# A graph layer with a mixture of experts: prologue, last stage and the order inside the gather loop

**Profile.** The page is one execution under the profiler, slowest core; times in us unless marked ns, Lnnn a source line. Parts: engine busy times, 40 slices in busy tenths (PEclk is TensorE's granted clock), DMA queues, the critical chain, the costliest instruction groups (busy, mean ns, idle before and its releaser), DMA issues.

```text
span 917.9 us, 15107 instructions
## 1 busy us (share of the span) xinstructions
PE 533.5 (58%) x4348; PEld 430.1 (47%) x4348; DVE 540.6 (59%) x1407; ACT 297.1 (32%) x699; POOL 621.3 (68%) x631
## 2 busy tenths in 40 slices
PE   0034444555555555566555655535699999999510
PEld 0022333334334443344444444324689999998410
DVE  6623356565556665645445455578467777775494
ACT  3501111112212111101100100110489988987522
POOL 6577777777777777777777777307577777776012
PEclk9995577666667576755666677655899999999955
DMA  7445465565555555544444444210233222224986
GB/s 190 139 143 158 149 182 166 176 200 178 174 169 171 172 169 167 151 132 127 128 126 125 127 133 125 79 45 1 71 101 94 89 89 82 75 80 104 211 150 85
DMA packets 64944, 120.09 MB, mean 131 GB/s; under 512 B 11568, under 2 KB 39392, under 8 KB 64893
## 3 DMA queue, kind: packets, MB, share of 16 engines
q0 software_dynamic: 29472, 72.56, 28.4%
q1 hardware_dynamic: 35272, 46.48, 17.8%
q10 hardware_dynamic: 148, 0.43, 0.2%
HBM read 100.21 MB, written 21.19 MB: 132 GB/s over the span
## 4 chain that ended last, share of the span: by engine, by line
POOL 44%; PE 21%; issue 15%; DMA 9%; DVE 7%; ACT 2%; ACTq 0%; POOLq 0%; SPq 0%; DVEq 0%
POOL arena L613 41%; PE PS L977 8%; PE PS L989 8%; DMA arena<-h_tab,arena 4%; DMA arena<-xh_tab,tok_of 2%; PE PS L965 1%; DMA W<-in_src 1%; PE PS L954 1%; ACT W L684 1%; DVE arena L1366 1%; DVE W L1362 1%; PE PS L857 1%; DVE W L1357 1%; PE PS L858 1%; DVE W L1350 1%
## 5 line engine op out<-in xcount | busy, mean ns | idle before, releaser
L613 POOL DMA_INDIRECT arena<-h_tab,arena x416 | 414.8, 997 | 136.5 <-issue 124.0
L857 PE MATMUL PS<-arena 128*128 128x257 f16 x416 | 150.3, 373 | 251.4 <-DMA arena<-h_tab,arena 249.6
L857 PEld LDWEIGHTS PS<-arena 128*128 128x128 f16 x416 | 53.1, 128 | 292.9 <-issue 204.2
L858 PE MATMUL PS<-arena 128*128 128x256 f16 x416 | 153.3, 379 | 0.0
L1140 DVE TENSOR_TENSOR AGG<-AGG,PS 128x384 f32 x52 | 28.9, 555 | 128.1 <-PE PS L864 122.5
L1099 DVE TENSOR_TENSOR arena<-iota,arena 128x512 f16<-128x512 f16 x104 | 71.1, 694 | 48.6 <-PE PS L858 41.9
L977 PE MATMUL PS<-arena,AGG 128*128 128x128 f16 x1536 | 98.6, 222 | 0.5 <-DVE AGG L1316 0.5
L728 ACT ACTIVATE arena<-PS 128x257 f32<-128x257 f32 x52 | 19.9, 383 | 242.0 <-PE PS L858 242.0
L989 PE MATMUL PS<-AGG,arena 128*128 128x256 f16 x768 | 95.8, 273 | 0.2 <-DVE arena L1327 0.2
L647 POOL DMA_INDIRECT z_tab<-arena,meta_of x64 | 71.4, 1115 | 31.4 <-issue 16.8
L641 POOL DMA_INDIRECT arena<-xh_tab,tok_of x64 | 75.7, 1182 | 23.1 <-ACT arena L798 11.3
(11 more groups left out here) (199 smaller groups left out, 942.0 us busy)
## 6 DMA issues: line engine op xcount, KB each, us to landing
W<-in_L_ffn_w SPq DMA_DIRECT2D x31, 512.0 KB, 4.2
arena<-h_tab,arena POOLq DMA_INDIRECT x416, 2.8
W<-z_tab SPq DMA_DIRECT2D x3, 1344.0 KB
arena<-h_tab SPq DMA_DIRECT2D x25, 125.0 KB
arena<-in_x SPq DMA_DIRECT2D x25, 125.0 KB
out<-arena SPq DMA_DIRECT2D x25, 125.0 KB
xh_tab<-arena SPq DMA_DIRECT2D x25, 125.0 KB
out<-W POOLq DMA_DIRECT2D x3, 672.0 KB, 6.9
```

Of the source, the lines that this page charges most:

```text
L613: g.indirect_dma_start(msg[:, s, u, 0:2 * D], None, h_tab[:, :], bass.IndirectOffsetOnAxis(ap=srcT[:, t:t + 1], axis=0)).then_inc(gathered ...
L857: t.matmul(p, oh[:, h, u, :], msg[:, s, u, D:2 * D + 1], start=first, stop=False)
L858: return t.matmul(p[:, 0:D], oh[:, h, u, :], msg[:, s, u, 0:D], start=False, stop=last)
```

**Timings so far.**

| | us |
|---|---|
| median of 3 runs (lowest to highest) | 923.63 (920.44 to 928.41) |
| the profiled execution | 919.82 |
| its span, first to last instruction | 917.9 |
| POOL busy / DVE busy / PE busy | 621.3 / 540.6 / 533.5 |
| gathers L613, 416 of them, busy | 414.8 |

**Task.**

```python
h   = layernorm(x)
agg = segment_sum(h[src], dst); deg = counts of dst      # 53125 edges, sorted by dst
x1  = x + h @ W_self + (agg / max(deg, 1)) @ W_neigh + b
xt  = layernorm(x1)
top2 of xt @ gate_w + gate_b; softmax over the two
moe = sum over the 2 experts of weight * (relu(xt @ w1 + b1) @ w2 + b2)
y   = xt + moe
out = x1 + layernorm(y) * gamma + beta
```

**Change tried.** Prologue: DVE zeroes the first plane of `AGG` at the very start and ACT copies it to the second; the rows of chunks 3 and 4 are made by DVE (`rows`), so that their scales need six operations on POOL; POOL makes the scales of chunk 1 before it converts the edge rows; ACT's three copies of the turned edge lists, and DVE's `edge_flags`, come after the last chunk.

Loop: in pass i the node work is now `mean` and `turn_h` for block i-2, `x1_sum` and `x1_norm` for i-3, `xt_low`, `turn_xt` and `gate` for i-4. The add and turn of a pass's second row moved to the next pass. DVE's two weight splits stand together at the end of a pass. The last pass and the last three blocks are written out: inside `x1_norm(23)` DVE makes the last add and `mean(24)`, inside `x1_norm(24)` it makes `xt_low(23)` and `gate_out(22)`.

Last stage: groups of 2, 4, 6, 6, 4 and 3 blocks. The inverse root is made on POOL with a power (`row_scales`), DVE subtracts the mean and multiplies by gamma in one operation per block, ACT scales. The last group is done on DVE alone, root included, x1 is added there, and SP stores it with a plain DMA.

```diff
-TAIL = [4, 6, 6, 6, 3]
+TAIL = [2, 4, 6, 6, 4, 3]
...
+            node_scales(1)
             pool.wait_ge(src_loaded, 4 * DMA)
             g.tensor_copy(srowf, srow).then_inc(rows_ready, 1)
-            for c in range(1, NPRO):
+            for c in range(2, NPRO):
                 node_scales(c)
...
+            def row_scales(q):
...
+                link(g.tensor_scalar(t0, mv3[s][:, 0:n, 1], EPS, None, ALU.add))
+                link(g.tensor_tensor(y, t0, mhalf[0:BT, 0:n], ALU.pow))
+                link(g.tensor_tensor(t1, y, y, ALU.mult))
+                link(g.tensor_tensor(t1, t1, t0, ALU.mult))
+                link(g.tensor_scalar(t1, t1, -0.5, 1.5, ALU.mult, ALU.add))
+                g.tensor_tensor(y, y, t1, ALU.mult).then_inc(scales_made, 1)
...
+            for q in range(NT - 1):
+                row_scales(q)
+                if q >= 1:
+                    add_out(q - 1)
+            add_out(NT - 2)
...
+            act.wait_ge(plane_zeroed, 1)
+            a.activation(AGG[:, 1, :], AGG[:, 0, :], ACT.Copy).then_inc(agg_zeroed, 1)
...
+            def rows(c):
+                dve.wait_ge(x_stats, c + 1)
+                for b in range(PRO_AT[c], PRO_AT[c + 1]):
+                    ins = v.tensor_scalar(H[:, b, :], X[:, b, :], mv0[:, b, 0:1], rstd0[:, b:b + 1], ALU.subtract, ALU.mult)
+                ins.then_inc(h_rows, 1)
+
+            low(0)
+            low(1)
+            for c in range(PRO_ACT, NPRO):
+                rows(c)
+            for c in range(2, NPRO):
                 low(c)
...
+            edge_flags()
-            for k in range(KC):
-                v.memset(AGG[:, k, :], 0.0).then_inc(agg_zeroed, 1)
...
                     quad_onehots(2 * i + 1, 0, QR * i)
+                    if depth >= 1:
+                        add(i - 1, 1)
+                    if depth >= 4:
+                        xt_low(i - 4)
                     quad_onehots(2 * i + 1, 1, QR * i + 1)
+                    if depth >= 3:
+                        x1_norm(i - 3)
+                    quad_onehots(2 * i + 2, 0, QR * i + 2)
                     add(i, 0)
...
+            quad(LAST, 2)
+            turn(LAST, 0)
+            turn_xt(NB - 3)
+            x1_sum(NB - 2)
             turn_h(NB - 1)
+            quad(LAST, 3)
+            gate(NB - 3)
+            turn(LAST, 1)
             x1_sum(NB - 1)
...
+                for c in range(n):
+                    ins = v.scalar_tensor_tensor(z[:, c, 0, :], z[:, c, 0, :], mv3[s][:, c, 0:1], gamma_b, ALU.subtract, ALU.mult)
+                ins.then_inc(centred, 1)
+            dve.wait_ge(centred, NT)
+            for c in range(n):
+                ins = v.scalar_tensor_tensor(Y[0:BT, b0 + c, :], z[:, c, 0, :], rstd3[s][:, c:c + 1], xb(b0, NB)[:, c, :], ALU.mult, ALU.add)
+            ins.then_inc(out_ready, 1)
```

More of the change, by code:

```diff
@@ L254, in build @@
         rstd3 = [part(TM)[0:BT, :] for _ in range(2)]
-        nmr3 = [part(TM)[0:BT, :] for _ in range(2)]
         tmp3 = [part(TM)[0:BT, :] for _ in range(2)]
+        last_tmp = part(2 * TM)[0:BT, :]
         def xb(lo, hi):
@@ L422, in rsqrt @@
             link(v.tensor_scalar(y.bitcast(i32), tmp[1].bitcast(i32), -1.0, float(0x5F3759DF), ALU.mult, ALU.add))
-            for _ in range(3):
+            for c in range(3):
+                if between and c == 1:
+                    between()
                 link(v.scalar_tensor_tensor(tmp[1], y, -0.5, y, ALU.mult, ALU.mult))
@@ L850, in _ @@
             pe.sem_inc(rows_turned, 1)
+            pe.sem_inc(x1_summed, 1)
+            pe.sem_inc(xtT_made, 1)
             pe.wait_ge(msg_ones, 1)
@@ L934, in _, with quad, turn @@
-            turn_xt(NB - 2)
+            def quad(i, s):
+                if s % 2 == 0:
+                    pe.wait_ge(sums_out, 2 * i + s // 2 + 1)
+                pe.wait_ge(oh_ready, QR * i + s + 1)
+                pe.wait_ge(gathered[s], QT * DMA * (i + 1))
+                for u in range(QT):
+                    ins = tile_sums(s // 2, s, u, s % 2, s % 2 == 0 and u == 0, s % 2 == 1 and u == QT - 1)
+                ins.then_inc(quads_done, 1)
+            def turn(i, g):
+                pe.wait_ge(sums_out, 2 * i + g + 3)
+                pe.wait_ge(adds_done, 2 * i + g + 1)
+                turn_row(g).then_inc(rows_turned, 1)
@@ new lines, in _ @@
+            for lo, hi, weights, depth in SPANS:
+                with pe.Fori(lo, hi) as i:
+                    quad(i, 0)
+                    if depth >= 1:
+                        turn(i - 1, 1)
+                    if depth >= 3:
+                        x1_sum(i - 3)
+                    if depth >= 4:
+                        turn_xt(i - 4)
+                    quad(i, 1)
+                    if depth >= 2:
+                        turn_h(i - 2)
+                    quad(i, 2)
+                    turn(i, 0)
+                    if depth >= 4:
+                        gate(i - 4)
+                    quad(i, 3)
@@ L935, in _ @@
+            quad(LAST, 0)
+            turn(LAST - 1, 1)
+            x1_sum(NB - 3)
+            turn_xt(NB - 4)
+            quad(LAST, 1)
+            turn_h(NB - 2)
+            gate(NB - 4)
+            quad(LAST, 2)
+            turn(LAST, 0)
+            turn_xt(NB - 3)
+            x1_sum(NB - 2)
             turn_h(NB - 1)
+            quad(LAST, 3)
+            gate(NB - 3)
+            turn(LAST, 1)
             x1_sum(NB - 1)
-            gate(NB - 2)
-            turn_xt(NB - 1)
-            gate(NB - 1)
+            for j in (NB - 2, NB - 1):
+                turn_xt(j)
+                gate(j)
@@ L998, in pe_step @@
             def pe_step(n, m=None):
-                for job, ahead in ((turn, 3), (up, 2), (down, 0)):
+                for job, ahead in ((turn_tok, 3), (up, 2), (down, 0)):
                     run_item(job, n, ahead, m)
```

252 lines of the change are left out of this document (139 added, 113 removed).

**Forecast.** POOL's gathers, one every 1.251 us, were taken to bound the loop. Terms -1.5 - 3.3 + 6.4 - 2.9 - 9.1 = -10.4 took the median 923.63 to 913.2 us; range 899 to 926.

**Effect.** The edit saved 0.9% of the run time.

The changed kernel takes 914.34 us (median of 11 runs, 912.98 to 918.34), the kernel before 922.42 us (median of its 11 runs beside them, 918.16 to 928.41). The ratio is 0.991, 95% interval 0.989 to 0.994, so 8.1 us less (6.0 to 10.0), just inside the one per cent that was called the same. Predicted were 913.2 us and a gain of 10.4. Of the closeness of 913.2 to 914.34, 1.2 us is luck: the sum started from the median of 3 runs of the kernel before, 923.63, which the 11 runs put at 922.42.

A forecast was written before the change was run, and what follows sets the result against it.

The forecast's parts named there:

- The slack of the ring: Gather loop: of the ring's 20 us (16 gathers) about 14 are slack, covering the added waits.
- Prologue start, -1.5: Prologue: the lows end earlier than 37.85, so the first gather starts 1.5 us sooner (bounds +0.5 and -3).
- First gather, -3.3: First gather: the memset leaves its side, saving 3.3 of 3.7 us (bounds 0 and -3.7).
- Loop, +6.4: Gather loop: one more one-hots hit per pass, 26 x 0.245 = +6.4 us (bounds -17.6 and +32.8).
- Bridge, -2.9: Last landing to last gate: earlier last add saves 6.6 us, part given back, net -2.9 (bounds -6.6 and 0).
- Last stage, -9.1: Last stage: regrouped work and root on POOL end it at 908.8, gaining 9.1 us (bounds -13 and 0).
- I take 0 for both: Last stage: more late x1 and a smaller first z group, 2.4 us each, cancel (bounds -2.4 and +2.4).
- 1 us of waiting for z rows: Last stage: DVE's wait for z rows before the moments of the group of 4 end, allowed 1 us.
- rival 3: Last stage gains little, POOL's scales held by DVE or z rows sharing DMA engines: 7 of 9.1 go, 920; chance 0.12.
- The first: Gather loop keeps its 17.6 us of excess: -16.8 in all, 906.8 us; chance 0.25.
- the second: Gather loop: DVE holds POOL nearly every time, up to +32.8, 939.6 us; decides from 34.4 us excess; chance 0.09.
- the fourth: Front and bridge do not do what the change says: 4 to 6 us go, 918 us; chance 0.07.

The follow-up runs named there:

- the gaps: Kernel before in quarter pieces, DVE waiting for each piece's own end: 924.65 us; same wait on the changed kernel in pieces with twelve x1 blocks early: 897.06 us.
- both new ends: The change's front and last stage: with the old loop and bridge of the kernel before 913.50 us, with the new ones (the changed kernel) 914.34 us.
- twelve early blocks: Changed kernel with twelve x1 blocks loaded early instead of six, and the low of chunk 2 ahead of the rows of chunk 4: 911.55 us.
- the parts by their medians: Kernel before with one group of the change's edits each: front 918.92 us, last stage 913.09 us, loop with bridge 928.33 us.
- the last stage alone: Kernel before with only the last stage of the change: 913.09 us, ratio 0.989.
- the kernel before in pieces: Kernel before with the loop's weight splits and one-hots each made as four shorter operations, nothing else: 916.71 us, ratio 0.993.

**Why the prediction was right, and where not.**

**What bounds the loop.** Right: POOL's floor of 1.251 us a gather, plus the rest of a DVE operation under way at its start. The floor did not move, and shorter DVE operations took most of the excess of the changed kernel away (27.0 to 8.5). The slack of the ring was right for the change (POOL never waited for PE) and used up by the gaps.

**Prologue start, -1.5.** Wrong, it is 0. The rows on DVE and the shorter scales did what the working says: from DVE's last statistics to the last low's end it is 13.1 us in all profiles of the new front and 15.7 to 16.3 in the old one. The step that failed is "the first gather starts 3.9 after the last", taken over as if it were fixed. It is 6.3 to 6.9 now. The stores of the last three chunks leave together behind the three lows, and the DMA engines, idle from 32 to 34, are full from 36 to 38, where the earlier trace rows had spread the stores over the gaps. Of the 2.6 that the interval grew by (6.56 for 3.92), 2.4 are the issue of the last store, which SP comes to 2.75 after the low for 0.4; the landing follows that by 3.2 in both kernels. The other 0.3 lie behind the landing, which the gather follows by 0.60 for 0.30. With one store sent earlier the issue came sooner, and landing and gather took most of it back. An 8 KB transfer of the instruction queue runs between POOL's branch and its first gather in all nine profiles of the new front and in none of the five of the old; that the gather waits for it isn't shown.

**First gather, -3.3.** Right: 4.63 became 1.27.

**Loop, +6.4.** Right in kind, and about right in size: +8.0 by four profiles of either order, though the medians with both new ends, 914.34 against 913.50, leave room for 3.3 (0.8 and the 2.5 of the bridge). The composition was only half right. By the operation at each gather's start the one-hots went from 7.2 to 12.4, +5.2, where 6.4 was expected; the splits went from 8.5 to 13.8, where "I leave their sum" said 0; all others went from 1.9 to 0.6. A pair without a gap can hold a start until the second has ended, as four gathers of this profile show, each 1.02 late.

**Bridge, -2.9.** Right: 66.2 to 66.6 became 63.3 to 64.6 in all but one profile, so about -2.5, with the foreseen wait for the store of `out`; why the one, twelve early blocks, has 65.8 stays open. The last gather lands at 592.99, and from there to the last gate's end it is 22.3; 22 was predicted.

**Last stage, -9.1.** Mis-sized. Five profiles of the new stage with six early blocks and whole operations give -4.4 to -7.8 against the 68.3 before, -6.5 on the mean. The term "I take 0 for both", for four more blocks of late x1 and a smaller first z group, held: the z loads start 2.0 later after the last scatter (6.23 for 4.25), the first group is there 2.4 sooner after that, and the first sum comes at 10.66 for 11.03. What was too small is the "1 us of waiting for z rows" behind it: it is 3.46 in this profile, and 1.3, 1.3, 1.6 and 4.4 in the other four. The end was too short as well. The plain store, taken as "not later", lands last in all these profiles, 1.1 behind the last accumulating DMA, and takes 6.4 to 6.7 from issue to landing where 3.6 were counted. So the sign "the accumulating DMAs should end the span" failed, and from POOL's last scale to the span's end it is 13.6 to 13.9 where 12.2 were counted. With twelve blocks early the stage gains 8.4 to 10.6 in three profiles. POOL's operations were held, as rival 3 said (1.65, 2.01 and 1.48 for 0.20), but the six of the group of 4 end 3.5 after its moments, less than the 4.2 that was taken.

**The rivals.** The first fell, the excess did not stay; the second too, for it decides from 34.4 us and the most seen is 30.5. Of the third the z loads came true, in this profile 2.5 beyond the 1 us allowed, about a third of its price; of the fourth the front. **The sum.** -10.4 was forecast, -8.1 came (6.0 to 10.0 by the interval). The terms as the profiles show them, 0 - 3.35 + 8.0 - 2.5 - 6.5, make -4.4; the parts by their medians make -8.3. So every mis-sized term missed to the same side, and the sum came nearer to the measured gain than its terms did to the profiles. Where the 3.9 between the two sums lie stays open, 2.6 of them for the last stage alone. A profile is one execution: both of the changed kernel's were the slowest of their runs, that of the kernel before was 2.6 under its median, and the untouched items stage alone varies by 2.5.

**What to carry to other kernels.**

When POOL issues the gathers that bound a loop, read the excess of each over the median and the DVE operation under way at its start: not the number of DVE operations counts but how long each, or an unbroken chain of them, lasts, so try cutting long two-input operations up before reordering them. Measure it in the order that will stay, since here the same cut took 18.5 us of gather time in the new order and none in the profile of the old, and see what the pieces do to the engine behind. A term that moves the producer of a store earlier is worth only what the queue passes on: here 2.6 to 2.8 us passed between the last low and the issue of its last store. Parts that meet in a loop with phases don't add up to the microsecond; measure the combination.

**What was not expected of the hardware.**

DVE operations that follow without a gap can hold a gather's start as one: at 91.69 a gather that starts 0.07 into the second split, while the first still has 0.01 to run, pays 1.02; in the kernel before in pieces a gather at this place pays 1.23 in six passes, and one that starts 0.2 before a piece's end pays 0.1. It isn't a rule: five starts of this kind got in after one piece.

What holds a start is narrow. In the profile of the changed kernel 73 gathers start inside a weight split (23) or one-hots (50) and no other operation. Of the 59 that find more than 0.125 us of it left, 56 are late by the rest of that operation less 0.125 to 0.135. The other three, which start 0.015 to 0.037 into the one-hots, are not late at all, and neither are the 14 that find 0.1 or less left. None of the 15 that start inside an addition that reads PSUM (L1243), of the 12 inside a reciprocal, or of the 2 inside statistics (L1269) is late by more than 0.001 us. In this profile long operations with two inputs from SBUF hold and those with one do not; only the tensor-scalar operations (L1252, L1274) do it in some cases and not in others. So it was never DVE's busy share. The rule of the Trainium skill in the same section (SBUF — State Buffer, "Who interferes with whom"), that a DVE operation with two SBUF inputs contends with a POOL instruction that reads SBUF, fits these starts better than its inference. One order of a loop can have 17.2 or 23.0 us of excess by what stands ahead of it alone.
